# Differential attention beside soft mixture-of-experts on 8 cores: the dispatch product five steps behind the logits in place of four

## The chip, the cores and the metric

The kernel runs on all 8 cores of one Trainium2 chip, in two dies of four. Every core runs the same program on its own 512 of the 4096 tokens. The metric is the device time of the slowest core, in microseconds. A core has five engines that run in step only through semaphores: TensorE (PE, matrix products), VectorE (DVE), ScalarE (ACT), GpSimd (POOL) and SyncE (SP, which here only issues transfers).

## What is computed

The reference normalises x (16 batches of 256 tokens, 128 channels) and adds two branches to it.

```python
xn = layernorm(x)
# differential attention: 16 heads, two causal softmaxes a1, a2 per head
o = a1 @ v1 - lam * (a2 @ v2)          # lam from four vectors lq1, lk1, lq2, lk2
attention = (0.2 * o) @ Wo
# soft mixture: 64 experts with 32 slots, tokens in groups of 256
logits = (xn @ phi_w.T + phi_b).reshape(t, z, 64, 32)
Dw, C = softmax(logits, axis=3), softmax(logits, axis=2)
X = clip(einsum('tznp,tzd->npd', Dw, xn))         # over all 4096 tokens
Y = einsum('npd,ndH->npH', tanh(layernorm(X)), expert_w) + expert_b
return x + attention + einsum('tznp,npH->tzH', C, Y)
```

## The kernel before

X needs all tokens, so every core computes the dispatch part for all 4096, and attention and combination only for its own 512. The dispatch part is cut into 128 steps n: 32 token tiles of 128 times 4 quarters of 512 slots. `tile_of(n)` (line 64) takes the own four tiles first, for all quarters (steps 0 to 15), then the other 28 tiles quarter by quarter; `FULL_AT` is 43, 71, 99 and 127, the steps at which a quarter is complete.

A step goes through four engines. PE makes the logits into one of two banks of `ps_l` (lines 137 to 139, three products). DVE takes the maximum of each expert's 32 slots (`gmax`, line 896) and subtracts it (line 903); for some odd steps (`via_pool`, line 85) ACT copies the logits out (line 672) and POOL subtracts (line 318). ACT exponentiates (line 681), DVE sums and inverts (lines 910, 918), POOL multiplies (line 331). Last, PE multiplies the tile's tokens by it and adds into `ps_x` (line 434, the dispatch product). The tile of step n lies in one of R buffers of `disp`. PE's loop issues, in step n, the dispatch product of step n - LAG and then the logits of step n + 1:

```python
                mix(some(MIX_BESIDE.get(n, 0)))
                dispatch(n - LAG)
                if n + 1 < STEPS:
                    logits(n + 1)
```

`ps_x` is one bank. For the own tiles ACT copies it to `slots` (`keep_slots`, line 687) after each quarter; when a quarter is complete, DVE adds the rest (`fill_slots`, line 924), and the first dispatch product of the next quarter waits for that. Two steps later PE transposes the quarter's slots into bank 2 of `ps_a` (line 537), DVE clips them and takes their statistics (`clip_slots`, lines 930 and 934). From `E_STEP` = `FULL_AT[2] + LAG + 4` on, three quarters go through normalisation, tanh, transposes and expert products (lines 748 to 759, 544, 554), the bias is added (line 941), and the mix products (line 563) add them into `ps_out`.

Attention runs beside it in 16 windows of 8 steps: from step 1 on, step n is place i = (n - 1) % 8 of window w = (n - 1) // 8. The order is written out by hand on each engine (`attend`): at place 0 PE transposes the probabilities of the window before (line 481, twelve transposes); at 1 and 2 it makes the scores in two parts (line 450), the first into bank 1, the second into bank 2, with bank 0; DVE reads bank 1 at place 1, bank 2 at 2, bank 0 at 3 (line 954). Odd windows project the next queries and keys at 4 to 6 (banks 1, 2, 0, 1); even windows make the values at 5 (banks 0 and 1), which ACT copies at 6 (lines 701, 702). A bank of `ps_a` is handed on by `take_bank` (line 395): PE waits until its last reader is done. In windows 4, 6, 8 and 10 at place 0 DVE takes a maximum over all 2048 slots of an own tile, in windows 5, 7, 9 and 11 at place 2 a sum (lines 976, 980).

Each engine's queue is worked off in order. SP's holds, in order: tokens, phi, the first weights, lambda's vectors, the second weights, the residual `xres` (line 278), the expert biases, two expert blocks, the weights of the later units as buffers come free, the last two expert blocks, the output.

Of the kernel before, what the change touches and what calls it, by code (L numbers as in the profile page):

```python
# [17 lines left out]
AX = mybir.AxisListType  # L18

P = 128  # L20
# [4 lines left out]
PT = NT // NCORES  # L25
OWN = PT // P
NXG = NTT // OWN
NH, DH = 16, 64
G = 4
GV = G * DH  # L30
NU = 2 * NH // G
NV = 2 * NU
# [7 lines left out]
NST = NS_ // P  # L40
N0 = NQ * OWN
STEPS = NQ * NTT
R = 6
LAG = 4
WIN = STEPS // NV
OFF = 1
LAMBDA_INIT = 0.8
# [94 lines left out]
def build(nc, x, x_own_t, w, lqk, phi_tb, phi_end, expert_w, expert_b, out):  # L142
    with ExitStack() as ctx:
        def sb(name, shape, dt=F32):
            return ctx.enter_context(nc.sbuf_tensor(name, shape, dt))
# [11 lines left out]
        xn = sb("xn", [P, NTT, D])  # L157
        xT = [sb(f"xT{h}", [P, NT], F32R) for h in range(2)]
        xs = [sb(f"xs{h}", [P, PT], F32R) for h in range(2)]
        xres = sb("xres", [P, PT])  # L160
        ident = sb("ident", [P, P])
        spare = sb("spare", [P, 1])
        mask = sb("mask", [P, S], BF16)
# [7 lines left out]
        disp = sb("disp", [P, R, BK])  # L171
        gmax, dsum, dinv = (sb(n, [P, R, EB]) for n in ("gmax", "dsum", "dinv"))
        slots = sb("slots", [P, NS_])
        comb = sb("comb", [P, OWN, NS_])
        cmax, csum = sb("cmax", [P, OWN, NP_]), sb("csum", [P, OWN, NP_])

        xslot = sb("xslot", [P, NST, D])
        xhT = sb("xhT", [P, 2, BK])
        eb = sb("eb", [P, NST, D])

        lq = sb("lq", [P, 4, DH])
        lprod, ldot, lexp, lam, neg_lam = sb("lprod", [P, 2, DH]), sb("ldot", [P, 2]), sb("lexp", [P, 2]), sb("lam", [P, 1]), sb("neg_lam", [P, 1])
        w_raw = sb("w_raw", [P, 2, W_QK + W_V + W_O])
        a_w = [sb(f"a_w{h}", [P, W_QK], F32R) for h in range(2)]
        v_w = [sb(f"v_w{h}", [P, W_V], F32R) for h in range(2)]
# [68 lines left out]
        @block.sync  # L254
        def _(sp):
            def load_weights(u):

                wait(sp, wo_lo, u - 1)
                wait(sp, v_lo, u - 1)
                sp.dma_start(raw(u), w[u]).then_inc(w_in[u % 2], 16)  # L260

            def load_experts(c):
                sp.dma_start(ew[c % 2][:], expert_w[c]).then_inc(ew_in[c % 2], 16)

            sp.dma_start(xn[:, 0:OWN, :], x[:, 0:OWN, :]).then_inc(x_in0, 16)
            sp.dma_start(phi_raw[:, quarter(0)], phi_tb[:, quarter(0)]).then_inc(phi_in[0], 16)
            load_weights(0)
            sp.dma_start(lq[:], lqk.partition_broadcast(P)).then_inc(lqk_in, 16)
            for j in range(1, NQ):
                sp.dma_start(phi_raw[:, quarter(j)], phi_tb[:, quarter(j)]).then_inc(phi_in[j], 16)  # L270
            sp.dma_start(xn[:, OWN:, :], x[:, OWN:, :]).then_inc(x_in1, 16)

            sp.wait_ge(ones_set, 2)
            for part in xT:
                row = f32(part[D - 1:D, columns(0)]).unsqueeze(1).to_broadcast([1, NXG - 1, PT])
                sp.dma_start(f32(part[D - 1:D, PT:]).rearrange("p (g c) -> p g c", c=PT), row).then_inc(ones_in, 16)
            load_weights(1)
            sp.dma_start(xres[:], x_own_t).then_inc(xres_in, 16)
            per_tile = expert_b.rearrange("(t r) h -> r t h", r=QT)
            for r in range(QT):  # L280
                sp.dma_start(eb[NP_ * r:NP_ * (r + 1)], per_tile[r].partition_broadcast(NP_)).then_inc(eb_in, 16)

            sp.wait_ge(phi_lo, NQ)
            for c in range(2):
                load_experts(c)
            for u in range(2, NU):
                load_weights(u)
            for c in range(2, NQ):

                sp.wait_ge(y_mm, c - 1)  # L290
                load_experts(c)
            sp.wait_ge(res_done, 1)
            sp.dma_start(out, xres[:]).then_inc(out_in, 16)
            sp.wait_ge(out_in, 16)

        @block.gpsimd
# [95 lines left out]
        def _(pe):  # L392
# [175 lines left out]
            def attend(w_, i):  # L568
                u = w_ // 2
                if i == 0 and 1 <= w_ <= NV:  # L570
                    transpose_probabilities(w_ - 1, T_ORDER[(w_ - 1) % 2])
                if i in (1, 2) and w_ < NV:
                    scores(w_, i - 1)
                if i == 3 and 1 <= w_ <= NV:
                    output(w_ - 1)
                if w_ % 2 == 0:
                    if i == 5 and u < NU:
# [54 lines left out]
        def _(act):  # L632
# [128 lines left out]
            def attend(w_, i):  # L761
                u = w_ // 2
                if i == 0 and 1 <= w_ <= NV:
                    take_transposed(w_ - 1)
                if w_ % 2 == 0 and i == 4 and 1 <= u <= NU:
                    output_high_part(u - 1)
                if w_ >= NV:
                    return
# [84 lines left out]
        def _(dve):  # L853
# [129 lines left out]

            def attend(w_, i):
                u = w_ // 2
                if w_ % 2 == 0 and i == 5 and 1 <= u <= NU:
                    output_low_part(u - 1)
                if w_ >= NV:
                    return
                if 1 <= i <= 3:  # L990
                    bank_max(w_, SB[i - 1:i])
                for t in range(OWN):
                    at = (w_ - C_WINDOW[t], i)
                    if at == C_MAX:
                        combine_max(t)
                    if at == C_SUM:
                        combine_sum(t)
# [12 lines left out]
            tokens_low(0, 0)  # L1010
            split_phi(0)
            dve.wait_ge(lqk_in, 16)
            nc.vector.tensor_tensor(lprod[:], lq[:, 0:4:2, :], lq[:, 1:4:2, :], ALU.mult).then_inc(lam_step, 1)
            dve.wait_ge(lam_step, 1)
            nc.vector.tensor_reduce(ldot[:], lprod[:], AX.X, ALU.add).then_inc(lam_step, 1)
            for n in range(LAST_STEP):
                if n == 4:
                    dve.wait_ge(x_in1, 16)
# [45 lines left out]
                add_bias(c, 2)  # L1064
            dve.wait_ge(xres_in, 16)
            dve.wait_ge(mix_mm, 1)
            nc.vector.tensor_tensor(xres[:], ps_out[:, 0, :], xres[:], ALU.add).then_inc(res_done, 1)


def declare(nc):  # L1070
# [42 lines left out]
```

## Time and profile before

| | |
|---|---|
| time, median of 3 runs (lowest to highest) | 432.68 us (431.83 to 433.07) |
| the profiled execution's own time | 431.92 us |
| its span on the slowest core | 429.9 us |
| spans of the 8 cores | 424.6 to 429.9 us |
| PE, DVE, ACT, POOL busy, share of the span | 88%, 77%, 69%, 64% |

The profile follows one execution on its slowest core, core 0. An engine's busy time is what its instructions took; PE's are pipelined and their ends modelled, so the distance between starts says more of their cost than their length. A timeline row gives the start from the span's begin, the time taken, engine, line, operation, out<-in and count; in brackets stands how long the engine was idle before it and whose result ended that. PE's clock is given as the mean share of its full 2.4 GHz that was granted.

### The profile page before, as it was taken

What the parts mean: (1) busy time and instruction counts of PE and PEld (TensorE: products, weight loads), DVE (VectorE), ACT (ScalarE), POOL (GpSimd) and SP (SyncE); (2) the same over time, 40 slices, a digit from 0 to 9 for tenths busy, and PEclk for the clock granted to TensorE, in tenths of its full rate; (3) what the DMA queues carried; (4) which work ended last, traced back from release to release, by engine and by line L of the source; (5) the groups of instructions that cost most, each with busy time, mean ns of one, the idle gap of its engine ahead of it and who ended that gap; (6) DMA issues with size and microseconds to landing.
All of it is one profiled execution on the core that took longest, in us unless ns stands there. A gap on an engine that the chain in (4) does not pass through costs nothing.

```text
span 429.9 us, 6571 instructions; the slowest of 8 cores (424.6 to 429.9 us)
## 1 busy us (share of the span) xinstructions
PE 380.4 (88%) x1848; PEld 236.1 (55%) x1848; DVE 332.8 (77%) x913; ACT 297.5 (69%) x764; POOL 274.8 (64%) x260
## 2 busy tenths in 40 slices
PE   0486598999997998799999979999999998999996
PEld 0344355556664654466556647665556655666543
DVE  1269956977888799957999797986968898858951
ACT  1486869798984867459676957589659879644650
POOL 2337564658667959878599948898596927234420
PEclk9999979999998999889999998999999999999999
DMA  7950610000100010000100010000100000220000
GB/s 192 307 114 2 195 45 1 2 2 0 45 0 2 1 44 1 2 0 1 43 2 1 2 43 2 0 2 2 42 2 0 2 1 2 98 100 2 0 0 26
DMA packets 5774, 14.20 MB, mean 33 GB/s; under 512 B 478, under 2 KB 2654, under 8 KB 5100
## 3 DMA queue, kind: packets, MB, share of 16 engines
q1 hardware_dynamic: 5164, 12.74, 10.0%
q10 hardware_dynamic: 576, 1.05, 0.9%
q8 instruction: 16, 0.26, 0.3%
q14 instruction: 18, 0.15, 0.1%
HBM read 13.50 MB, written 0.26 MB: 32 GB/s over the span
## 4 chain that ended last, share of the span: by engine, by line
PE 32%; DVE 18%; ACT 18%; POOL 17%; issue 11%; DMA 3%; DVEq 0%; SPq 0%; ACTq 0%; POOLq 0%
PE ps_x L434 10%; POOL disp L331 8%; PE ps_a L450 4%; POOL comb L343 4%; DVE csum L980 3%; DVE gmax L896 3%; POOL disp L318 3%; PE ps_out L563 3%; DMA w_raw<-w 3%; ACT disp L681 3%; ACT e L715 2%; PE ps_l L138 2%; PE ps_l L137 2%; PE ps_l L139 2%; DVE disp L903 2%
## 5 line engine op out<-in xcount | busy, mean ns | idle before, releaser
L331 POOL TENSOR_TENSOR disp<-disp,dinv 128x512 f32<-128x512 f32 x128 | 136.1, 1063 | 116.2 <-DVE dinv L918 114.9
L434 PE MATMUL ps_x<-disp,xn 128*128 128x512 f32 x256 | 138.3, 624 | 10.6 <-POOL disp L331 5.9
L681 ACT ACTIVATE disp<-disp 128x512 f32<-128x512 f32 x128 | 80.5, 629 | 36.6 <-POOL disp L318 34.0
L910 DVE TENSOR_REDUCE dsum<-disp 128x16 f32<-128x512 f32 x128 | 86.5, 676 | 23.3 <-ACT disp L681 23.1
L137 PE MATMUL ps_l<-phiT,xT 128*128 128x512 f32 x128 | 99.5, 777 | 1.5 <-DVE disp L903 1.4
L715 ACT ACTIVATE e<-e,neg_max 128x256 f32<-128x256 f32 (+1 forms) x128 | 56.7, 446 | 20.3 <-DVE neg_max L954 20.1
L896 DVE TENSOR_REDUCE gmax<-ps_l 128x16 f32<-128x512 f32 x72 | 47.8, 664 | 17.7 <-PE ps_l L139 17.3
L434 PEld LDWEIGHTS ps_x<-disp,xn 128*128 128x128 f32 x256 | 41.6, 193 | 28.8 <-issue 14.3
L138 PE MATMUL ps_l<-phiT,xT 128*128 128x512 f32 x128 | 51.4, 401 | 0.0
L139 PE MATMUL ps_l<-phiT,xT 128*128 128x512 f32 x128 | 50.9, 398 | 0.0
L903 DVE TENSOR_TENSOR disp<-ps_l,gmax 128x512 f32<-128x512 f32 x72 | 49.1, 682 | 0.0
L450 PE MATMUL ps_a<-qk 64*128 64x256 f32 (+1 forms) x256 | 39.7, 370 | 7.6 <-ACT pT L729 5.0
L137 PEld LDWEIGHTS ps_l<-phiT,xT 128*128 128x128 f32 x128 | 24.7, 193 | 36.9 <-issue 36.8
L318 POOL TENSOR_TENSOR disp<-disp,gmax 128x512 f32<-128x512 f32 x40 | 42.1, 1053 | 0.0
L138 PEld LDWEIGHTS ps_l<-phiT,xT 128*128 128x128 f32 x128 | 24.7, 193 | 28.5 <-issue 28.3
L672 ACT ACTIVATE disp<-ps_l 128x512 f32<-128x512 f32 x40 | 23.5, 588 | 20.8 <-PE ps_l L139 20.8
L450 PEld LDWEIGHTS ps_a<-qk 64*128 64x128 f32 x256 | 24.9, 197 | 22.4 <-ACT pT L729 9.5
L954 DVE CUSTOM_DVE_ANT_0 e<-ps_a,mask 128x256 f32<-128x256 f32 (+1 forms) x128 | 36.7, 334 | 0.0
L918 DVE RECIPROCAL dinv<-dsum 128x16 f32<-128x16 f32 x128 | 31.2, 244 | 0.1
L896 DVE TENSOR_REDUCE gmax<-disp 128x16 f32<-128x512 f32 x40 | 27.1, 678 | 2.1 <-ACT disp L672 2.0
L729 ACT ACTIVATE pT<-ps_a 128x512 f32<-128x512 f32 x48 | 25.1, 598 | 5.1 <-PE ps_a L481 5.0
L337 POOL TENSOR_TENSOR e<-e,inv 128x1024 f32<-128x1024 f32 x15 | 28.5, 1897 | 0.0
(121 smaller groups left out, 648.9 us busy)
## 6 DMA issues: line engine op xcount, KB each, us to landing
w_raw<-w SPq DMA_DIRECT2D x8, 448.0 KB, 3.5
phi_raw<-expert_w SPq DMA_DIRECT2D x2, 1024.0 KB, 6.2
phi_last<-expert_w SPq DMA_DIRECT2D x2, 1024.0 KB, 8.9
xn<-x SPq DMA_DIRECT2D x1, 1792.0 KB, 16.0
phi_last<-phi_end ACTq DMA_DIRECT2D x4, 256.0 KB, 9.4
phi_raw<-phi_tb SPq DMA_DIRECT2D x4, 256.0 KB, 9.9
eb<-expert_b SPq DMA_DIRECT2D x4, 256.0 KB, 12.4
xn<-x SPq DMA_DIRECT2D x1, 256.0 KB, 7.4
```

Source lines behind the costliest of these rows:

```text
L137: pe.matmul(out, w_hi, m_hi, start=start, stop=False, skip_group_check=True)
L138: pe.matmul(out, w_hi, m_lo, start=False, stop=False, skip_group_check=True)
L139: return pe.matmul(out, w_lo, m_hi, start=False, stop=stop, skip_group_check=True)
L318: nc.gpsimd.tensor_tensor(by_expert(dst), by_expert(src), gmax[:, n % R, :].unsqueeze(2).to_broadcast([P, EB, NP_]), ALU.subtract).then_in ...
L331: nc.gpsimd.tensor_tensor(part, part, dinv[:, n % R, :].unsqueeze(2).to_broadcast([P, EB, NP_]), ALU.mult).then_inc(d_norm, 1)
L434: pe.matmul(ps_x[:, 0, :], xn[:, t, :], disp[:, n % R, :], start=opens(n), stop=closes(n)).then_inc(xt_mm, 1)
L450: return pe.matmul(to, queries, keys, start=(i, tile) in ((0, 1), (1, 0), (1, 1)), stop=True, skip_group_check=True)
L681: nc.scalar.activation(part, part, ACT.Exp).then_inc(d_exp, 1)
L715: ins = nc.scalar.activation(dst, dst, ACT.Exp, bias=neg_max[:, c:c + 1], scale=-1.0, accum_out=total[:, c:c + 1])
L896: nc.vector.tensor_reduce(gmax[:, n % R, :], by_expert(src), AX.X, ALU.max).then_inc(g_done, 1)
L903: nc.vector.tensor_tensor(by_expert(disp[:, n % R, :]), by_expert(logits_copy(n) if copied(n) else bank(n)), gmax[:, n % R, :].unsqueeze(2 ...
L910: nc.vector.tensor_reduce(dsum[:, n % R, :], by_expert(disp[:, n % R, :]), AX.X, ALU.add).then_inc(d_sum, 1)
```

## The change

The lag of the dispatch product behind the logits goes from 4 to 5 and the number of buffers from 6 to 8. Everything that is placed by LAG moves one step later against the attention windows: `keep_slots`, `fill_slots`, `transpose_slots`, `clip_slots`, and with `E_STEP` (107 becomes 108) the tanh, hidden, expert, bias and first mix steps; step 107 becomes one that goes through POOL. The loops run one step longer (`LAST_STEP` 133), and three conditions change so that the last window's output, which is issued after the loop, is not issued in it as well. To make room, lambda's vectors share memory with `xslot` and the residual with the first quarter of `slots`; its load now waits for the transposes of that quarter and stands behind the weights in SP's queue.

```diff
--- before.py
+++ after.py
@@ -40,8 +40,8 @@
 NST = NS_ // P
 N0 = NQ * OWN
 STEPS = NQ * NTT
-R = 6
-LAG = 4
+R = 8
+LAG = 5
 WIN = STEPS // NV
 OFF = 1
 LAMBDA_INIT = 0.8
@@ -157,7 +157,6 @@
         xn = sb("xn", [P, NTT, D])
         xT = [sb(f"xT{h}", [P, NT], F32R) for h in range(2)]
         xs = [sb(f"xs{h}", [P, PT], F32R) for h in range(2)]
-        xres = sb("xres", [P, PT])
         ident = sb("ident", [P, P])
         spare = sb("spare", [P, 1])
         mask = sb("mask", [P, S], BF16)
@@ -171,6 +170,7 @@
         disp = sb("disp", [P, R, BK])
         gmax, dsum, dinv = (sb(n, [P, R, EB]) for n in ("gmax", "dsum", "dinv"))
         slots = sb("slots", [P, NS_])
+        xres = slots[:, 0:PT]
         comb = sb("comb", [P, OWN, NS_])
         cmax, csum = sb("cmax", [P, OWN, NP_]), sb("csum", [P, OWN, NP_])
 
@@ -178,8 +178,9 @@
         xhT = sb("xhT", [P, 2, BK])
         eb = sb("eb", [P, NST, D])
 
-        lq = sb("lq", [P, 4, DH])
-        lprod, ldot, lexp, lam, neg_lam = sb("lprod", [P, 2, DH]), sb("ldot", [P, 2]), sb("lexp", [P, 2]), sb("lam", [P, 1]), sb("neg_lam", [P, 1])
+        lq = xslot[:, 0:2, :].rearrange("p a (b d) -> p (a b) d", d=DH)
+        lprod = xslot[:, 2, :].rearrange("p (b d) -> p b d", d=DH)
+        ldot, lexp, lam, neg_lam = sb("ldot", [P, 2]), sb("lexp", [P, 2]), sb("lam", [P, 1]), sb("neg_lam", [P, 1])
         w_raw = sb("w_raw", [P, 2, W_QK + W_V + W_O])
         a_w = [sb(f"a_w{h}", [P, W_QK], F32R) for h in range(2)]
         v_w = [sb(f"v_w{h}", [P, W_V], F32R) for h in range(2)]
@@ -265,7 +266,7 @@
             sp.dma_start(xn[:, 0:OWN, :], x[:, 0:OWN, :]).then_inc(x_in0, 16)
             sp.dma_start(phi_raw[:, quarter(0)], phi_tb[:, quarter(0)]).then_inc(phi_in[0], 16)
             load_weights(0)
-            sp.dma_start(lq[:], lqk.partition_broadcast(P)).then_inc(lqk_in, 16)
+            sp.dma_start(lq, lqk.partition_broadcast(P)).then_inc(lqk_in, 16)
             for j in range(1, NQ):
                 sp.dma_start(phi_raw[:, quarter(j)], phi_tb[:, quarter(j)]).then_inc(phi_in[j], 16)
             sp.dma_start(xn[:, OWN:, :], x[:, OWN:, :]).then_inc(x_in1, 16)
@@ -275,7 +276,6 @@
                 row = f32(part[D - 1:D, columns(0)]).unsqueeze(1).to_broadcast([1, NXG - 1, PT])
                 sp.dma_start(f32(part[D - 1:D, PT:]).rearrange("p (g c) -> p g c", c=PT), row).then_inc(ones_in, 16)
             load_weights(1)
-            sp.dma_start(xres[:], x_own_t).then_inc(xres_in, 16)
             per_tile = expert_b.rearrange("(t r) h -> r t h", r=QT)
             for r in range(QT):
                 sp.dma_start(eb[NP_ * r:NP_ * (r + 1)], per_tile[r].partition_broadcast(NP_)).then_inc(eb_in, 16)
@@ -285,12 +285,14 @@
                 load_experts(c)
             for u in range(2, NU):
                 load_weights(u)
+            sp.wait_ge(xq_mm, 1)
+            sp.dma_start(xres, x_own_t).then_inc(xres_in, 16)
             for c in range(2, NQ):
 
                 sp.wait_ge(y_mm, c - 1)
                 load_experts(c)
             sp.wait_ge(res_done, 1)
-            sp.dma_start(out, xres[:]).then_inc(out_in, 16)
+            sp.dma_start(out, xres).then_inc(out_in, 16)
             sp.wait_ge(out_in, 16)
 
         @block.gpsimd
@@ -571,7 +573,7 @@
                     transpose_probabilities(w_ - 1, T_ORDER[(w_ - 1) % 2])
                 if i in (1, 2) and w_ < NV:
                     scores(w_, i - 1)
-                if i == 3 and 1 <= w_ <= NV:
+                if i == 3 and 1 <= w_ < NV:
                     output(w_ - 1)
                 if w_ % 2 == 0:
                     if i == 5 and u < NU:
@@ -762,7 +764,7 @@
                 u = w_ // 2
                 if i == 0 and 1 <= w_ <= NV:
                     take_transposed(w_ - 1)
-                if w_ % 2 == 0 and i == 4 and 1 <= u <= NU:
+                if w_ % 2 == 0 and i == 4 and 1 <= u < NU:
                     output_high_part(u - 1)
                 if w_ >= NV:
                     return
@@ -983,7 +985,7 @@
 
             def attend(w_, i):
                 u = w_ // 2
-                if w_ % 2 == 0 and i == 5 and 1 <= u <= NU:
+                if w_ % 2 == 0 and i == 5 and 1 <= u < NU:
                     output_low_part(u - 1)
                 if w_ >= NV:
                     return
@@ -1010,9 +1012,9 @@
             tokens_low(0, 0)
             split_phi(0)
             dve.wait_ge(lqk_in, 16)
-            nc.vector.tensor_tensor(lprod[:], lq[:, 0:4:2, :], lq[:, 1:4:2, :], ALU.mult).then_inc(lam_step, 1)
+            nc.vector.tensor_tensor(lprod, lq[:, 0:4:2, :], lq[:, 1:4:2, :], ALU.mult).then_inc(lam_step, 1)
             dve.wait_ge(lam_step, 1)
-            nc.vector.tensor_reduce(ldot[:], lprod[:], AX.X, ALU.add).then_inc(lam_step, 1)
+            nc.vector.tensor_reduce(ldot[:], lprod, AX.X, ALU.add).then_inc(lam_step, 1)
             for n in range(LAST_STEP):
                 if n == 4:
                     dve.wait_ge(x_in1, 16)
@@ -1064,7 +1066,7 @@
                 add_bias(c, 2)
             dve.wait_ge(xres_in, 16)
             dve.wait_ge(mix_mm, 1)
-            nc.vector.tensor_tensor(xres[:], ps_out[:, 0, :], xres[:], ALU.add).then_inc(res_done, 1)
+            nc.vector.tensor_tensor(xres, ps_out[:, 0, :], xres, ALU.add).then_inc(res_done, 1)
 
 
 def declare(nc):
```

## Rows read from the trace of the kernel before

**Rows 1.** Busy time in two stretches: us, engine busy (instructions), PE clock, DMA share, GB/s.

```profile
180.00:190.00 10.00, 10.00 (x41) 5.54 (x40) 6.46 (x24) 3.35 (x9) 6.22 (x6) 0.68 0.01 2
...
390.00:400.00 10.00, 10.00 (x57) 5.97 (x56) 8.91 (x24) 6.04 (x16) 3.56 (x4) 1.00 0.01 2
```

**Rows 2.** PE's waits after 50 us: in total, times, the longest, in us.

```profile
PE ps_x L434 <- DVE slots L924: 4.6, 2, 3.0
...
PE ps_x L434 <- POOL disp L331: 0.8, 2, 0.4
```

**Rows 3.** PE's waits over the whole run, one of them.

```profile
PE ps_x L434 <- POOL disp L331: 5.9, 6, 2.0
```

**Rows 4.** Timeline at the loop's end: start, us, engine, line, instruction, count, [idle before].

```profile
409.88 2.75 PE L434 MATMUL ps_x<-disp,xn 128*128 128x512 f32 x6
...
412.66 0.69 DVE L924 TENSOR_TENSOR slots<-ps_x,slots 128x512 f32<-128x512 f32 x1 [2.52 <-PE ps_x L434]
```

**Rows 5.** Timeline of the start, ACT and PE.

```profile
49.19 0.23 ACT L816 ACTIVATE root<-var 128x28 f32<-128x28 f32 x1 [1.10 <-DVE var L864]
...
52.27 1.56 ACT L729 ACTIVATE pT<-ps_a 128x512 f32<-128x512 f32 x3
...
52.91 2.20 PE L450 MATMUL ps_a<-qk 64*128 64x256 f32 x8 [2.83 <-ACT pT L729]
...
61.77 0.60 ACT L687 ACTIVATE slots<-ps_x 128x512 f32<-128x512 f32 x1 [2.74 <-PE ps_x L434]
```

**Rows 6.** Timeline of steps 48 to 51, PE and DVE.

```profile
169.39 1.10 PE L434 MATMUL ps_x<-disp,xn 128*128 128x512 f32 x2 [1.56 <-DVE slots L924]
...
175.03 0.66 PE L537 MATMUL ps_a<-ident,slots 128*128 128x128 f32 x4
...
178.80 0.71 DVE L930 TENSOR_SCALAR xslot<-ps_a 128x512 f32<-128x512 f32 x1
...
179.56 2.07 PE L450 MATMUL ps_a<-qk 64*128 64x256 f32 x8 [2.31 <-DVE xslot L930]
...
180.33 0.67 DVE L910 TENSOR_REDUCE dsum<-disp 128x16 f32<-128x512 f32 x1
...
182.13 0.42 DVE L954 CUSTOM_DVE_ANT_0 e<-ps_a,mask 128x256 f32<-128x256 f32 x1
```

**Rows 7.** Timeline of steps 76 and 77, PE and DVE.

```profile
255.88 0.63 DVE L924 TENSOR_TENSOR slots<-ps_x,slots 128x512 f32<-128x512 f32 x1
...
256.66 1.10 PE L434 MATMUL ps_x<-disp,xn 128*128 128x512 f32 x2 [3.02 <-DVE slots L924]
...
259.16 0.68 DVE L910 TENSOR_REDUCE dsum<-disp 128x16 f32<-128x512 f32 x1
```

**Rows 8.** Timeline of step 107, PE and DVE.

```profile
343.43 1.13 PE L450 MATMUL ps_a<-qk 64*128 64x256 f32 x8 [0.29 <-DVE xslot L930]
...
345.38 0.68 DVE L903 TENSOR_TENSOR disp<-ps_l,gmax 128x512 f32<-128x512 f32 x1
...
346.42 0.42 DVE L954 CUSTOM_DVE_ANT_0 e<-ps_a,mask 128x256 f32<-128x256 f32 x1
```

**Rows 9.** Timeline of steps 117 to 119, PE and ACT.

```profile
373.73 0.80 PE L137 MATMUL ps_l<-phiT,xT 128*128 128x512 f32 x1
...
377.75 1.28 ACT L722 ACTIVATE e<-e,inv 128x128 f32<-128x128 f32 x4 [1.15 <-DVE inv L962]
...
378.94 0.61 ACT L681 ACTIVATE disp<-disp 128x512 f32<-128x512 f32 x1
...
381.03 0.28 PE L137 MATMUL ps_a<-v_w,xs 128*128 128x256 f32 x1
...
382.45 0.60 PE L544 MATMUL ps_a<-ident,xslot 128*128 128x128 f32 x4
...
383.58 0.38 ACT L701 ACTIVATE v_sb<-ps_a 128x256 f32<-128x256 f32 x1
...
384.46 0.50 ACT L702 ACTIVATE v_sb<-ps_a,neg_lam 128x256 f32<-128x256 f32 x1
```

## The prediction, made before the changed kernel was run

> **What bounds the kernel now.** I read the busy time by stretch first, then PE's waits, then the timeline at each wait. From about 60 us on TensorE's queue is the bound: in 390 to 400 us PE is busy for all of its 10 us while ACT and POOL are far below [rows 1]. So what counts is where PE stands idle. Of its waits after 50 us, those at what the change moves are 4.6 us in two pieces for the filled slots [rows 2] and 2.6 in two for the clipped slots, 2.31 and 0.29 [rows 6, 8]; for POOL's normalised tile, which is what a later dispatch product would relieve, it is only 0.8 us in two pieces [rows 2]. Over the whole run that last wait is 5.9 us in six [rows 3]; the other four lie before 50 us, where DVE, not PE, sets the pace. The end of the loop is PE's too: three dispatch products run back to back in 2.75 us, 0.9 each, and DVE sits idle 2.52 us until the last is done [rows 4].
>
> **The change, part by part.** Step numbers are the loop's; "4|i" below means window 4, place i. All sums are made against the profiled execution (431.92 us: a span of 429.9 and 2.0 around it), which lies 0.76 under the median of the runs shown, 432.68; I put the sum on that median.
>
> *One more product in arrears.* The number of products is the same, but when PE is held at a moment that another engine sets, it now has one product more still to do. The first such moment is the wait for ACT's copies of the transposed probabilities, from 50.1 to 52.9 us [rows 5]. At the end PE has no idle time to take the product in [rows 4]. Cost: one product, +0.9 (ends: 0, if a later wait takes it in, and 0.9).
>
> *Slots kept one step later (line 687).* The copy out of ps_x for quarter 0 moves from step 7 to step 8, on ACT behind the square root at 49.19. There ACT runs without a pause until the copies at 52.27 for which PE waits [rows 5], so its 0.6 us lands on the path: +0.5. Against it, ACT now waits 2.74 us at step 11 for the product of step 7 [rows 5]; that wait moves to step 12, behind PE's output product. Ends: -2.7, if it all comes back, and +0.6. I take +0.5: the copy is a whole row, and the wait moves with its product.
>
> *POOL's tile.* Both later waits go: -0.8 (ends -0.8 and 0).
>
> *Eight buffers.* A buffer is overwritten eight steps later and its product ends one step later, so the waits on xt_mm stay as loose as they were; no wait for a buffer stands among PE's [rows 2]. Nothing.
>
> *First fill and clip.* The fill of quarter 0 moves from step 48 (5|7) to 49 (6|0). There twelve transposes stand ahead of the product that needs it, so the 1.56 us at 169.39 goes [rows 6]. But DVE runs in one piece through this stretch, so what it does later is hardly earlier for that. The transposes of the slots move from 6|1 to 6|2, where PE first puts half of the scores into bank 2, the same bank that the transposes want. They must now wait until DVE has read that bank at the end of its own step 51. In the trace DVE finishes that read at 182.55; the clip and its statistics no longer stand ahead, 178.80 to 180.33, or 1.53 us, so it ends at 181.0. PE, which was released at 179.56, is held until 181.0: +1.45. It has the scores (1.13 at full clock [rows 8]) behind it and the transposes (0.66) ahead of it, which is 0.47 better: **+1.0**. The product and the logits stand behind the transposes and wait with them. Ends: -3.9 (both old waits vanish) and +1.5.
>
> *Second fill and clip.* The fill moves from step 76 (9|3) to 77 (9|4). It was late because DVE came out of a long sum over all slots. Now step 76's vector work comes ahead of it: DVE opened step 77 at 259.16, or 258.6 without the fill before it; 0.63 of fill, and PE goes on at 259.4 [rows 7]. By then PE has done the logits and six projection products, some 2.55 us at full clock (an estimate: logits 1.1 and six passes of 0.24, from the distances of such starts), which in the trace come after 256.66, so to 259.2. So this wait remains, but it takes in the product in arrears: -0.7 (ends -3.0 and +0.2). The transposes at 9|6 meet a bank that was released a step before: nothing.
>
> *Third fill and clip.* The fill at 13|0 has twelve transposes for cover, as before it had none and needed none. The transposes at 13|2 meet the same bank 2: DVE's read ends at 346.84 [rows 8], less 1.53 for the clip, less the subtraction of step 107 that now goes to POOL (0.68): 344.6. PE was released at 343.43 after 0.29 idle. +1.2, less 0.47: **+0.8** (ends -0.3 and +1.2). POOL's extra 1 us here is under its idle time.
>
> *Experts.* All steps of the expert chain move by one against the windows. The second expert product goes from 14|4 to 14|5, right behind the value products, and wants their bank 1, which ACT empties at 14|6. PE, from the logits of step 117 at 373.73, has two logits (1.1 each), four transposes and a product (some 1.0 in starts) and the value products (1.42, from 381.03 to 382.45): ready at 378.3. ACT normalises scores from 377.75 (1.28), does an exponential (0.61), then four copies of the values (383.58 to 384.96, 1.38): 381.0 [rows 9]. That is 2.7 us of idle PE where it had none at all. The reciprocal on DVE that ACT waits for stands behind the second bias addition, which moves a step on, so ACT may start earlier by one such vector operation, some 0.6 to 0.7: **+2.0** (ends 0, if ACT is ready in time, and 2.7). Held behind it are the mix products, a dispatch product and the logits; the bias addition on DVE waits too, with nothing urgent behind it.
>
> *Shared buffers.* Lambda's vectors lie in space that is first written at step 51. The residual's load now stands on SP's queue behind the last weights and ahead of the third experts' load; it is one issue, nothing behind it waits for its landing, and only the last addition reads it. At the start the bias loads behind it gain a place, and they are wanted at step 116. Nothing, covered by the whole second half. The dropped calls at the loop's end are those that follow it anyway.
>
> *The clock.* PE's granted clock was 0.68 in 180 to 190 us, right after the wait of 2.31 [rows 1, 6], which is 3.2 of 10 us lost to the lower of its levels, 1.2 GHz. Those losses stand in the time of before, at waits that stay, so I add nothing; ends 0 and +3.4. The Trainium skill, "TensorE: Matmul & The Clock Gate", section "HAM oscillation — how this bites in real kernels", says that PE pays for re-warming after every idle gap long enough. [...]
>
> Sum: 0.9 + 0.5 - 0.8 + 1.0 - 0.7 + 0.8 + 2.0 = 3.7, so 432.7 + 3.7 = **436.4 us**.
>
> **Rivals.** *The fills find cover* (faster; the other side): at steps 49 and 77 PE works on transposes and projections while DVE fills. For: both waits for the slots, 1.56 and 3.02, stand right ahead of the product [rows 6, 7]. Against: DVE, not the order on PE, is late there. It decides if DVE reads bank 2 at step 51 before 179.6, when the later wait costs nothing more: -1.56 - 3.02 - 0.8 + 0.9 = -4.5, 428.2 us. *All waits for POOL come back*: 5.9 us [rows 3], 426.8 us; against it, four of six fall where DVE is the pace. The Trainium skill, "Perfetto Trace Analysis", section "Optimization Strategy", reads a gap that keeps repeating as a sign of too few buffers; by that rule this rival would win, and the trace speaks against it, as the waits do not recur in the long middle. *The clock*: the new waits lower it once more, 436.4 + 3.4 = 439.8 us. *Nothing moves*: ACT is early at the experts, the clip waits cancel against the old ones, and the arrears against POOL's waits: +0.1, 432.8 us; for it, most of the edits only shift who waits.
>
> **How the numbers follow.** Forecast 0.55, clock 0.07, nothing 0.18, cover 0.14, POOL 0.06. A measurement of this kernel can tell about 0.3% from no change, so between 431.4 and 434.0 it is the same. Faster 0.20, same 0.18, slower 0.62. The forecast's own range is 434.0 to 439.0, the sum with about half of each term's way to its ends. For 8 in 10 I go up to the clock's case, 440.5, and down into the cover case, 430.0; the rest of that and POOL's case are left out.
>
> **What would show it.** Right: PE's waits for POOL after 50 us gone; a wait of over 4 us before the slots' transposes at step 51, named after the bank read (line 954), and one of about a microsecond at step 107; a wait of about 2 us before the second experts' products, for ACT's copy of the values; the fill's wait at step 49 gone, at step 77 still over 2 us. Wrong: PE idle after 50 us smaller than before, or no wait at the experts. Then the cover rival, or the null, has it.

## The result, and the profile after

The changed kernel takes 438.76 us (median of 4 runs, 438.39 to 440.2) where the kernel before took 432.88 beside it on the same chip: a ratio of 1.0142, interval [1.0123, 1.0161], so 5.3 to 7.0 us slower. The forecast was 436.4 within 430.0 to 440.5. Its sign held, and so did the places of the new waits that it named; several of its terms had the wrong size.

PE's waits after 50 us in the kernel after, to be read beside [rows 2] (columns as there; lines of the program are 2 higher than before):

```profile
PE ps_a L539 <- DVE neg_max L956: 4.3, 2, 3.1
...
PE ps_x L436 <- DVE slots L926: 2.7, 1, 2.7
PE ps_a L483 <- issue: 2.6, 3, 1.1
PE ps_a L556 <- ACT v_sb L704: 2.0, 1, 2.0
...
PE ps_x L436 <- ACT slots L689: 1.5, 1, 1.5
...
PE ps_a L408 <- ACT xn L654: 1.2, 1, 1.2
PE ps_a L483 <- ACT xhT L761: 0.9, 1, 0.9
```

The row of POOL's normalised tile is gone, one of the two waits for the filled slots too, and the waits for the clip. In their place stand the slots' transposes behind DVE's read of the bank (L539, two pieces), the second expert products behind ACT's copies of the values (L556, 2.0), and others that the prediction didn't have: the first dispatch product behind a kept slot copy (L436 <- ACT slots), transposes of tokens behind ACT's normalisation (L408 <- ACT xn), transposes of probabilities behind ACT's copy of a hidden tile (L483 <- ACT xhT), and three more waits of such transposes, shown under "issue" (L483), which come up again under POOL's waits below.

Where the time went is seen by following one instruction. I took the start of the first logits product (line 137) of each step from the two timelines, each against its own step 0, and subtracted. Step 0 itself starts at 24.8 us in the profile after and at 22.7 in the one before. That is no part of the change: the kernel of the first experiment, with the old lag, starts it at 24.5. What comes after is:

| stretch | predicted | traced |
|---|---|---|
| start to step 24 | +0.5 | +1.98 |
| steps 24 to 48 | 0 | -1.6 |
| steps 48 to 56, first fill and clip | +1.0 | -0.1 |
| steps 76 to 88, second fill | -0.7 | -1.4 |
| steps 106 to 108, third clip | +0.8 | +0.9 |
| steps 108 to 117, hidden tiles | 0 | +0.4 |
| steps 117 to 122, experts | +2.0 | +4.2 |
| from the last logits to the last dispatch product | +0.9 | +0.9 |

POOL's waits (-0.8 predicted) lie in the stretches not listed, which come to 0.0. The fall at steps 24 to 48 is the clock's: behind a wait of some 2.5 us that both kernels have (131.63 before), before's stretch of 131 to 141 us had a granted clock of 0.83, after's of 135 to 145 had 1.00. The sum is 5.2; with the 2.1 of the later start it is the difference of the two spans, 437.2 - 429.9 = 7.3.

Each column of starts is that of one core, the slowest. A profile holds all eight cores of its execution, and the same reading on the others shows which rows belong to the program. The rows from step 106 on are the same on all eight to 0.1 us. Those for steps 24 to 48, 48 to 56 and 76 to 88 are not: they depend on whether the clock falls on that core, which differs from core to core though the waits are equally long.

The timeline after at the places that the prediction named, PE first (start, us, engine, line, instruction, count, [idle before]), then DVE:

```profile
178.97 1.13 PE L452 MATMUL ps_a<-qk 64*128 64x256 f32 x8
183.22 1.09 PE L539 MATMUL ps_a<-ident,slots 128*128 128x128 f32 x4 [3.12 <-DVE neg_max L956]
...
261.75 1.10 PE L436 MATMUL ps_x<-disp,xn 128*128 128x512 f32 x2 [2.69 <-DVE slots L926]
...
345.90 0.63 PE L539 MATMUL ps_a<-ident,slots 128*128 128x128 f32 x4 [1.23 <-DVE neg_max L956]
...
364.31 1.50 PE L483 MATMUL ps_a<-ident,e 128*128 128x128 f32 x12 [0.94 <-ACT xhT L761]
...
382.58 1.48 PE L556 MATMUL ps_a<-phi_last,xhT 128*32 128x128 f32 x32 [1.99 <-ACT v_sb L704]
384.00 4.94 PE L565 MATMUL ps_out<-comb,eb 128*128 128x512 f32 x8
...
416.25 3.60 PE L436 MATMUL ps_x<-disp,xn 128*128 128x512 f32 x8
...
182.64 0.42 DVE L956 CUSTOM_DVE_ANT_0 e<-ps_a,mask 128x256 f32<-128x256 f32 x1
```

At 183.22 PE goes on right after DVE's read, which began at 182.64. This core was 2.2 to 2.4 us later than the other at steps 48 and 50, so in the times of before that is 180.8 to 181.0; the prediction had 181.0. At 382.58 the wait is 1.99 us where 2.0 was predicted. The last PE row answers to [rows 4]. A product is two instructions there, so four products run back to back where there were three, in 3.60 us in place of 2.75.

The granted clock of PE behind the two longest new waits, and behind the fill's wait at step 77, kernel after (stretch: length, busy of PE, weight load, DVE, ACT, POOL; clock; DMA share, GB/s):

```profile
180.00:190.00 10.00, 6.88 (x29) 3.99 (x28) 7.30 (x29) 4.22 (x12) 6.32 (x7) 0.66 0.00 0
...
261.00:271.00 10.00, 9.25 (x41) 6.44 (x42) 9.20 (x22) 7.74 (x21) 9.54 (x9) 1.00 0.01 2
...
384.00:394.00 10.00, 10.00 (x31) 5.46 (x29) 4.16 (x8) 1.23 (x2) 1.30 (x2) 0.87 0.32 107
```

and the kernel before, where the experts' stretch and the step after the second fill stood:

```profile
257.00:267.00 10.00, 10.00 (x34) 6.81 (x32) 7.76 (x26) 7.32 (x21) 7.45 (x7) 0.83 0.01 2
...
383.00:393.00 10.00, 10.00 (x75) 6.61 (x74) 7.81 (x17) 5.83 (x13) 6.06 (x5) 1.00 0.00 1
```

Behind the new wait at the experts the clock is at its lower level of 1.2 GHz for part of the stretch; before, it was at 1.00 there. Behind the second fill it is the other way round on these two cores, though both wait there, 2.69 and 3.02 us.

### The profile page after: what moved, and what is told of

The parts are those of the page before. It is cut to its first block, busy times and chain, and to the rows that moved or that the text cites. A ratio compares the mean times of both kernels' runs of the same rounds, so it can differ in the third digit from the quotient of the medians.

```text
span 437.2 us, 6569 instructions; the slowest of 8 cores (433.5 to 437.2 us)
## 1 busy us (share of the span) xinstructions
PE 379.4 (87%) x1848; PEld 236.3 (54%) x1848; DVE 332.7 (76%) x912; ACT 298.2 (68%) x765; POOL 275.6 (63%) x261
## 4 chain that ended last, share of the span: by engine, by line
PE 36%; ACT 18%; DVE 17%; POOL 14%; issue 10%; DMA 3%; DVEq 0%; SPq 0%; ACTq 0%
PE ps_x L436 11%; POOL disp L333 7%; POOL comb L345 3%; DVE csum L982 3%; PE ps_a L452 3%; DMA w_raw<-w 3%; PE ps_out L565 3%; ACT disp L683 3%; PE ps_l L137 3%; DVE gmax L898 3%; PE ps_l L138 3%; POOL disp L320 3%; PE ps_l L139 3%; PE ps_a L483 3%; ACT e L717 2%
## 5 line engine op out<-in xcount | busy, mean ns | idle before, releaser
L436 PE MATMUL ps_x<-disp,xn 128*128 128x512 f32 x256 | 137.4, 621 | 5.5 <-DVE slots L926 2.7
L898 DVE TENSOR_REDUCE gmax<-ps_l 128x16 f32<-128x512 f32 x71 | 47.1, 663 | 16.7 <-PE ps_l L139 16.1
L436 PEld LDWEIGHTS ps_x<-disp,xn 128*128 128x128 f32 x256 | 41.7, 192 | 22.5 <-issue 14.3
L320 POOL TENSOR_TENSOR disp<-disp,gmax 128x512 f32<-128x512 f32 x41 | 43.0, 1048 | 0.0
L452 PE MATMUL ps_a<-qk 64*128 64x256 f32 (+1 forms) x256 | 37.2, 351 | 3.8 <-ACT pT L731 3.8
L138 PEld LDWEIGHTS ps_l<-phiT,xT 128*128 128x128 f32 x128 | 24.9, 194 | 27.9 <-issue 27.6
L452 PEld LDWEIGHTS ps_a<-qk 64*128 64x128 f32 x256 | 23.3, 186 | 17.8 <-issue 9.0
L483 PE MATMUL ps_a<-ident,e 128*128 128x128 f32 x192 | 24.0, 274 | 5.8 <-issue 3.0
```

Source lines behind the costliest of these rows:

```text
L138: pe.matmul(out, w_hi, m_lo, start=False, stop=False, skip_group_check=True)
L320: nc.gpsimd.tensor_tensor(by_expert(dst), by_expert(src), gmax[:, n % R, :].unsqueeze(2).to_broadcast([P, EB, NP_]), ALU.subtract).then_in ...
L436: pe.matmul(ps_x[:, 0, :], xn[:, t, :], disp[:, n % R, :], start=opens(n), stop=closes(n)).then_inc(xt_mm, 1)
L452: return pe.matmul(to, queries, keys, start=(i, tile) in ((0, 1), (1, 0), (1, 1)), stop=True, skip_group_check=True)
L898: nc.vector.tensor_reduce(gmax[:, n % R, :], by_expert(src), AX.X, ALU.max).then_inc(g_done, 1)
```

## The experiments

Ratios are to the kernel before, run beside on the same chip; "us" with a sign is the ratio less 1, or the difference of two ratios, times 432.9. A difference of two kernels carries both intervals.

**The memory and the buffers alone** (the changed kernel with the old lag):

```diff
-LAG = 5
+LAG = 4
```

> The changed kernel with the lag put back to 4, so eight buffers and the shared memory alone. Theory of places (the loss comes from where the moved steps meet the attention windows): everything stands where it stood before, 432.9 us, within 1 us. Rival of the memory (shared buffers, the later load of the residual or eight buffers cost something): 434 to 439. A gain from eight buffers alone would show as under 431.5.

Ratio 0.9997 [0.9977, 1.0018]. Eight buffers, the shared vectors and the later residual cost nothing and bring nothing beyond the interval, some 0.9 us either way. The Trainium skill, "Perfetto Trace Analysis", section "Optimization Strategy", says that gaps that keep repeating can mean too few buffers; here two more buffers by themselves changed nothing that can be measured.

**The expert chain, in part.** Hidden, expert and mix steps back at their old places, while the tanh steps stay one later:

```diff
-HIDDEN_STEP = [E_STEP + n for n in (4, 9, 11)]
-EXPERT_STEP = [E_STEP + n for n in (8, 10, 13)]
-MIX_BESIDE = {E_STEP + 10: 4, STEPS - 2: 1, STEPS - 1: 1, STEPS: 1}
+HIDDEN_STEP = [E_STEP + n for n in (3, 8, 10)]
+EXPERT_STEP = [E_STEP + n for n in (7, 9, 12)]
+MIX_BESIDE = {E_STEP + 9: 4, STEPS - 2: 1, STEPS - 1: 1, STEPS: 1}
```

> The changed kernel with the hidden, expert and mix steps of the expert chain put back to the steps of before, all else at lag 5. Theory of places: the 1.99 us wait at the second expert products, the 0.94 at the transposed probabilities behind the hidden transposes and the clock's fall behind the first (1.7) go, so 438.8 - 4.6 = 434.2 us. Rival of the lag itself (one more product in arrears, paid wherever PE is held): these waits are only moved on, 438 to 439.

Ratio 1.0099 [1.0068, 1.0131]: missed. The two waits did go, but a new one came, since I had moved the consumers and not the tanh that they wait for. Its timeline and the clock behind it:

```profile
361.39 1.11 PE L546 MATMUL ps_a<-ident,xslot 128*128 128x128 f32 x4 [1.91 <-ACT xslot L755]
```

```profile
362.00:372.00 10.00, 10.00 (x45) 6.35 (x44) 6.08 (x14) 8.40 (x19) 3.87 (x5) 0.88 0.01 2
```

So this kernel doesn't tell what the chain costs; the one at 1.0059 below does.

**The clips alone back** (line 611 and the same condition in DVE's loop):

```diff
-                    if n == FULL_AT[j] + LAG + 3:
+                    if n == FULL_AT[j] + LAG + 2:
```

> The changed kernel with the transposes of the slots, the clip and its statistics put back one step, so to the steps of before; the fill stays one step later. Theory of places: PE's wait at step 107 for DVE's read of bank 2 goes from 1.2 to about 0.3, that at step 51 goes back from 3.1 to a wait for the clip of about 2.3, with scores instead of transposes behind it: -0.8 to -1.5, so 437.3 to 438.0. Rival (the wait at step 51 is the larger loss, as the prediction sized it, +1.0 there and +0.8 at step 107): 436.9 or less.

Ratio 1.008 [1.0055, 1.0105], 2.7 us less than the changed kernel: missed, as the gain is larger than expected, and not for the rival's reason, since from step 48 to 56 this profile is no faster than the changed kernel's (27.8 us both). The wait at 345.9 is gone, 0.9 by the starts of the steps. The rest is the clock at the experts. PE waits there as long as in the changed kernel, but at full clock behind it:

```profile
381.67 1.08 PE L556 MATMUL ps_a<-phi_last,xhT 128*32 128x128 f32 x32 [1.99 <-ACT v_sb L704]
```

```profile
382.00:392.00 10.00, 10.00 (x58) 5.85 (x50) 4.72 (x9) 1.27 (x3) 2.38 (x2) 1.00 0.30 107
```

Steps 117 to 122 cost 2.5 here where they cost 4.2 in the changed kernel. It is so on seven of this execution's eight cores; on the eighth the clock falls, and they cost 4.2. In the changed kernel's execution it falls there on all eight.

**The old lag up to step 23** (`SWITCH = 24`; `keep_slots` too):

```diff
+        def due(n):
+            return n - 4 if n < SWITCH else n - LAG if n > SWITCH else -1
...
-                dispatch(n - LAG)
+                dispatch(due(n))
```

> The changed kernel with a lag of 4 up to step 23 and of 5 from there, so that the copies of the kept slots stand at the steps of before. Theory: ACT sets the pace up to step 24, where the changed kernel's logits were 2.0 us behind; that goes, and the product in arrears is taken on where PE is busy: -2.0 to -2.9, so 436 to 437. Rival (the start's loss is taken in by later waits on DVE): 438 to 439.

Ratio 1.0111 [1.0077, 1.0144], that is 1.3 us less than the changed kernel or 437.7, above what was expected. In its profile step 24 starts 2.6 us earlier against step 0 than in the changed kernel (-0.64 in place of +1.98), and the last dispatch product still 2.5 earlier; in the measured times half of that is left.

**Clips and the whole expert chain back, lag 5 kept**, first without and then with the old lag up to step 23:

```diff
-E_STEP = FULL_AT[SLOTS_A - 1] + LAG + 4
+E_STEP = FULL_AT[SLOTS_A - 1] + LAG + 3
...
-                    if n == FULL_AT[j] + LAG + 3:
+                    if n == FULL_AT[j] + LAG + 2:
```

> Lag 5 with the slots' transposes, the clip, the tanh steps and the whole expert chain at the steps of before; left of the change are the later product, the fill and the kept slots one step later, eight buffers and the shared memory. Theory of places: the waits at steps 107, 113 and 118 (1.2, 0.9, 2.0) are gone; the start's 2.0 and the product in arrears (0.9) stay, the second fill and POOL's waits give back about 1.5: 433 + 1.4, so 434 to 435.5 us. Rival of the lag itself: 437 or more.

> The same with a lag of 4 up to step 23 and 5 from there. Theory: what is left of the change costs nothing, and the fills' waits (1.6 at step 49 gone, 3.0 at step 76 become 2.7) and POOL's 0.8 come back in part: 431 to 433 us. Rival: even with all places kept the product in arrears costs its 0.9 and more, 434 or more.

Ratios 1.0013 [0.9999, 1.0026] and 0.9966 [0.9941, 0.9991]: the first a little under what was expected, the second within it. Places alone are worth 5.6 us of the 6.1, and the start another 2.0. What is left of the change, the lag from step 24 on with the fills a step later and the eight buffers, is slightly faster than before.

**The whole chain back, clips left late** (only the `E_STEP` line above):

> The changed kernel with the whole expert chain (tanh, hidden, experts, bias, mix) at its old steps, while the slots stay a step later. If the chain's places cost what the trace of the changed kernel shows from step 112 on (0.9 for the hidden tiles, 2.0 and the clock behind it at the experts), 434.5 to 436. Rival: the time lost there was lost to the clock and comes back at another wait: over 437.5.

Ratio 1.0059 [1.0038, 1.0079]: 3.6 us less than the changed kernel. Of 108 to 122 nothing is left in its profile: the step's start differs from before by 2.3 at step 108 and by 1.8 at every step from 110 to 127, and the clock behind the experts' place is

```profile
386.00:396.00 10.00, 10.00 (x74) 6.76 (x73) 8.07 (x17) 5.15 (x12) 5.50 (x5) 1.00 0.00 1
```

Its second fill has the same wait as the changed kernel's, but another clock behind it:

```profile
262.02 1.32 PE L436 MATMUL ps_x<-disp,xn 128*128 128x512 f32 x2 [2.68 <-DVE slots L926]
```

```profile
262.00:272.00 10.00, 9.97 (x34) 6.64 (x35) 7.59 (x19) 6.66 (x16) 9.22 (x8) 0.83 0.01 2
```

**One clip moved in the kernel before.** Lag 4 and all else as it was; the slots' transposes and clip by a list, before [50, 78, 106]. First quarter one step later, then the third, then the first two steps later:

```diff
-                    if n == FULL_AT[j] + LAG + 3:
+                    if n == SLOT_STEP[j]:
...
+SLOT_STEP = [51, 78, 106]
```

> The kernel before with one edit: the transposes and the clip of quarter 0 at step 51 in place of 50, all else as it was. The prediction's term (wait for the bank's read until 181.0, scores behind in place of transposes): +1.0 alone, 433.5 to 434.5. What the changed kernel's trace showed (nothing, as the scores no longer run at the low clock): 432 to 433.3. Rival: a later clip always gains, as at step 52: 430 or less.

Ratio 0.9988 [0.9965, 1.0011]: nothing, as the trace after had said and not as the prediction had. The wait is there, as predicted, and on the slowest core the clock behind it is as low as in [rows 1]; on six of the other seven it stays at 1.00:

```profile
182.08 1.09 PE L538 MATMUL ps_a<-ident,slots 128*128 128x128 f32 x4 [3.12 <-DVE neg_max L955]
```

```profile
181.00:191.00 10.00, 8.92 (x37) 5.36 (x37) 6.25 (x25) 3.23 (x9) 6.21 (x6) 0.68 0.00 0
```

With [50, 78, 107]:

> The kernel before with one edit: the transposes and the clip of quarter 2 at step 107 in place of 106. The prediction's term is +0.8: 433.3 to 434. If the wait of 1.2 lowers the clock as well, 435 to 436. If it is covered, 432.4 to 433.1.

Ratio 1.0021 [1.0006, 1.0037], or +0.9 [0.3, 1.6]: the prediction's +0.8. The wait is longer than after, since this kernel has no extra POOL step to take the subtraction from DVE; the kernel at 1.0059, which has none either, waits 1.8 as well. On six of the eight cores the clock falls close to it, but that costs nothing here: the two others need the same 36.0 us from step 106 to 117 (before: 35.1).

```profile
348.44 0.63 PE L538 MATMUL ps_a<-ident,slots 128*128 128x128 f32 x4 [1.80 <-DVE neg_max L955]
```

With [52, 78, 106]:

> The kernel before, lag 4, with the first quarter's slots transposed and clipped two steps later, at step 52 (6|3) in place of 50 (6|1), when bank 2 has been read and no scores are waiting for it. Theory of places: the wait of 2.3 us at step 51 and most of the clock's fall behind it (up to 3.4) go: 428 to 431 us. Rival (DVE is the pace there, the wait only moves to the next transposes into bank 2, at step 53): 432 to 433.

427.9 us, ratio 0.988 [0.9862, 0.9898]: faster than both kernels, and at the lower end of what was expected. Two steps later no scores want bank 2 (place 6|3). The timeline and the clock:

```profile
182.77 0.66 PE L538 MATMUL ps_a<-ident,slots 128*128 128x128 f32 x4
...
186.08 0.63 PE L531 MATMUL ps_a<-ident,comb 128*128 128x128 f32 x4 [1.08 <-DVE xslot L931]
```

```profile
182.00:192.00 10.00, 8.92 (x54) 6.20 (x50) 9.57 (x32) 8.13 (x25) 9.58 (x10) 1.00 0.01 2
```

The wait of 2.31 [rows 6] became one of 1.08, and the clock stays at 1.00 where it was 0.68 [rows 1]: by step 56 the core is 4.2 us ahead. Only 1.2 of that is idle time; the rest is the clock, which in before's stretch lost 3.2. The other cores show it apart. All eight of this kernel take 23.7 us for steps 48 to 56, and on none does the clock fall there. In the kernel before all eight wait the same 2.3 us; core 4, whose clock stays at 1.00 behind it, takes 24.8 us, three cores take 26.4, and four take 27.9, core 0 among them. So the wait is worth 1.1, and the clock behind it 1.6 or 3.2. Another 1.2 is gained at the second fill, where the clock stays up too.

**The sum over all slots a step later too** (to clear DVE ahead of the second fill):

```diff
-C_MAX, C_SUM = (0, 0), (1, 2)
-C_NORM, C_OUT = [(1, 3), (1, 4), (1, 6), (1, 7)], [(2, 4), (2, 6), (2, 7), (3, 7)]
+C_MAX, C_SUM = (0, 0), (1, 3)
+C_NORM, C_OUT = [(1, 4), (1, 5), (1, 6), (1, 7)], [(2, 4), (2, 6), (2, 7), (3, 7)]
```

> The same, with DVE's sums over all slots of a tile one step later (place 3 of their window, behind the second fill of step 76 instead of ahead of it) and the four normalising pieces on POOL at places 4 to 7. Theory: PE's wait of 3.0 us for the second fill and the clock's fall behind it go as well, 3 to 4 us less than the kernel with the slots later: 424.5 to 428 us. Rival (the sum's 3.7 us on DVE only hold up the subtraction of step 77, and PE waits for that): the same as that kernel, within 1 us.

Ratio 0.9977 [0.9963, 0.999]: missed, and worse than without it. The second fill's wait is gone, but POOL now normalises the combine weights in four places in a row, and its dispatch tiles come late again and again; that the one makes the other is read from the order, and not tried by itself (whole run; before 5.9 in six [rows 3]):

```profile
PE ps_x L435 <- POOL disp L332: 10.2, 14, 2.0
...
PE ps_x L435 <- DVE slots L925: 2.0, 1, 2.0
```

**Everything that helped, together** (lag 5, old lag up to step 23, chain at its old steps, clips at [52, 78, 106]):

> The changed kernel with the old lag up to step 23, the expert chain at its old steps, and the slots' transposes at steps 52, 78 and 106. If the places are all that counts, the gain of the later first clip (432.9 to 427.9 with lag 4) is had on top of this start: 427 to 428.5. Rival: with lag 5 the fill stands a step later, its wait is already another, and the later clip brings less: 429.5 to 432.

Ratio 0.9924 [0.9903, 0.9945]. The rival's number held, not its reason. Against the kernel with only the clip moved, its profile loses 3.1 us up to the last dispatch product, nearly all in three pieces: 0.9 for the product in arrears, 1.2 at step 37 and 1.3 at steps 78 to 80. The second is this core's own clock: steps 35 to 40 take 17.8 us on it and at most 16.7 on the seven others. The last is the clock too, which falls there on all eight cores of this kernel and on one of the other's, behind a wait that is no longer; this kernel's wait and clock, and then those of the kernel with only the clip moved:

```profile
258.39 1.20 PE L441 MATMUL ps_x<-disp,xn 128*128 128x512 f32 x2 [2.69 <-DVE slots L931]
```

```profile
258.00:268.00 10.00, 9.61 (x32) 6.54 (x33) 8.48 (x21) 6.68 (x18) 8.79 (x8) 0.83 0.01 2
```

```profile
254.13 1.10 PE L435 MATMUL ps_x<-disp,xn 128*128 128x512 f32 x2 [3.02 <-DVE slots L925]
```

```profile
256.00:266.00 10.00, 9.86 (x41) 6.51 (x40) 9.31 (x28) 8.29 (x23) 9.98 (x9) 1.00 0.01 2
```

So the longer lag adds nothing once the clip stands well.

## Why the prediction was right where it was, and wrong where it was not

**Product in arrears, +0.9.** Right: 0.86 between the last logits and the last dispatch product, in all five profiles of lag 5 where I took it (after, and the kernels at 1.0059, 1.0013, 0.9966 and 0.9924).

**Slots kept later, +0.5.** Too small: it is 1.98 on this core and 1.5 in the mean of the eight. I followed the first of the four copies and the ACT wait behind the second. The rows that I missed are at the other end, in the kernel after, ACT and PE:

```profile
51.39 0.58 ACT L689 ACTIVATE slots<-ps_x 128x512 f32<-128x512 f32 x1
...
52.11 1.10 PE L436 MATMUL ps_x<-disp,xn 128*128 128x512 f32 x2 [1.54 <-ACT slots L689]
...
92.79 0.60 ACT L689 ACTIVATE slots<-ps_x 128x512 f32<-128x512 f32 x1 [2.84 <-PE ps_x L436]
...
97.80 1.64 ACT L654 ACTIVATE xn<-xn,shift,rstd 128x128 f32<-128x128 f32 x4
...
99.50 0.66 PE L408 MATMUL ps_a<-ident,xn 128*128 128x128 f32 x4 [1.21 <-ACT xn L654]
```

At the first copy PE itself waits, as the next quarter's first product may not start before ps_x is read. By step 16 this core is at +1.27; other waits and stretches of low clock lie in between (step 12 is at -0.1), so what the first copy alone costs isn't shown. At the last copy ACT stands idle for 2.84 us, a window's exponentials queue behind it, then the normalisation, and PE waits 1.21 for that: step 24 is at +1.98, and these 0.7 from step 16 on are the same on all eight cores. With the old lag up to step 23 step 24 is at -0.6 to +0.2, in the profiles of the three kernels that have it.

**POOL's waits, -0.8.** They went, but nothing came of it. The transposes of the probabilities behind them are POOL's as well, and now wait instead (kernel after):

```profile
221.54 1.90 POOL L339 TENSOR_TENSOR e<-e,inv 128x1024 f32<-128x1024 f32 x1
...
223.54 1.50 PE L483 MATMUL ps_a<-ident,e 128*128 128x128 f32 x12 [0.73 <-issue]
```

PE goes on 0.1 us after POOL's normalisation of e ends. The wait stands under "issue", so the releaser is read from the times. The second of the two waits is replaced in the same way (0.74 at 316.43).

**Eight buffers and shared memory, 0.** Right, by the first experiment.

**First fill and clip, +1.0.** The mechanism was right in the main: the fill's wait at step 49 is gone, and the new one ends when predicted. But it is 3.12 long, not "over 4 us"; the prediction's own terms give some 3.3 (idle from 177.25 in the trace before, less 0.66 for the transposes, plus 1.13 for the scores, until 181.0). In place of the fill's 1.56 the probability transposes ahead of it now wait 1.14, again behind POOL's normalisation of e. And the size was off. I charged 1.13 of scores at full clock behind the wait, but in the time of before they took 2.07 [rows 6], at the low clock; the transposes that now stand there take 1.09. That is 0.98 saved where I counted 0.47, so on these two cores the clock hides the cost. Core 4 of before and core 6 of after keep the full clock there and take 24.8 and 25.3 us for steps 48 to 56: +0.5. One clip moved alone came to -0.5 [-1.5, +0.5], with the clock staying up on six of its cores and on one of before's.

**Second fill, -0.7.** The wait stayed, as predicted, and the product in arrears was done ahead of it, yet the profile of the kernel at 1.0059, where the clock fell as it did before, shows about 0: +0.7 at step 76, +0.6 at step 80, +0.9 at step 88. The -1.4 of the kernel after is the fall of the clock that its slowest core lacks: three of its cores take 35.0 us for steps 76 to 88, and five, on which the clock falls, 36.6; before's eight, on all of which it falls, take 36.3 to 36.7.

**Third clip, +0.8.** Right: 0.9 in the trace, 0.9 measured alone.

**Experts, +2.0.** The wait is 1.99, from the engine and line named. Two things were missing. The hidden tile's transposes, a step later, fall right ahead of a window's probability transposes in bank 2, and PE waits 0.94 at 364.31 for ACT's copy. And the clock fell behind the wait: from step 117 to 122 it costs 4.2 on every core. The kernel with the clips alone back has the same wait, mostly without the fall, and there it costs 2.5; so the term is 2.5 where I had 2.0, and the clock adds 1.7. Bringing the chain back gave 3.6 us.

**The clock, 0.** This was the third rival's mechanism, and at the experts it held: 1.00 before, 0.87 after, and the clock falls there on all eight cores of the kernel after and on none of the kernel before. The Trainium skill, "TensorE: Matmul & The Clock Gate", section "HAM oscillation — how this bites in real kernels", says that PE pays for warming up again after every idle gap long enough. The gaps of that section's case are longer than this wait; here the measurement decides, and a low clock followed a wait of 1.99 us. Nor is it a price per wait. The waits of 2.7 to 3.0 us at the second fill are followed by a low clock on some cores and by a full one on others, and so is the wait of 1.99 us once the clips stand at their old steps. In the profile after, two falls of before are missing (at steps 36 and 78, -1.6 and about -1.5), so the traced sum is 5.2; without those two it would be some 8.3.

**The other rivals.** Cover and "nothing moves" fall with the ratio. POOL's 5.9 us didn't come back. By its time the clock's rival, 439.8 (the range's end of 440.5 is called its case, but its own sum is 439.8), came nearer to the measured 438.8 than the forecast did.

**Luck.** That the sum of 3.7 ended up only 2.4 short of the measured 6.1 owes something to errors of opposite sign. The start (+1.5 more than forecast), POOL's waits (+0.8), the second fill (+0.7 with the clock as before), the hidden tiles (+0.4) and the experts (+2.2) cost more than forecast; the first clip cost 1.1 less, and two falls of the clock that the kernel before has (-3.1) did not come on the core traced.

What stays open is what decides whether the clock falls. It isn't the kernel alone and not the wait's length: in one execution of one kernel the same wait, equal to within 0.05 us on all eight cores, is followed by a low clock on some and a full one on others. No run here shows what does decide it, and the profiles show one execution each.

## What to carry to other kernels

Where an order of work is written by step numbers, a lag moves every step that is counted from it past the work that is not; price each of those moves, at each of its repetitions, by the bank or buffer that it now shares with its new neighbours. When a wait is taken away, look at what the same late engine gives next, as that is where the wait goes. And try each placement by itself: the one edit that moved a clip by two steps brought more than the lag and all buffers, while a further step that looked just as good took most of that back.

## What the runs showed of the hardware

A wait's cost is not its length. Removing 1.2 us of idle time at the first clip brought the core 4.2 us forward by step 56, because the granted clock stayed at 1.00 where it had been 0.68. And the same fill wait is followed by 0.83 in three profiles shown here (waits of 3.02, 2.68 and 2.69) and by 1.00 in two (2.69 and 3.02), so neither its length nor its place in the program decides it; the cores of one execution differ in the same way. Where cores of one execution, or kernels with the same wait, can be set side by side, a fall costs 1.6 or 3.2 us at the first clip, 1.6 at the second fill, 1.7 at the experts, and nothing behind the third clip moved alone. So terms of a few tenths of a microsecond are mostly smaller than what the clock adds or takes, and one core's trace isn't enough to size them.
